# Graph attention with residual norm: GpSimd's h and u instructions in pieces of 256 columns, and the adjacency test on GpSimd

### What does this kernel compute?

```python
def edge_scores(h, a_k):
    return leaky_relu(einsum('bid,bjd->bij', h * a_k[:, 0], h), 0.2)
scores = where(adj == 1, edge_scores(x, a_0), -9e15)
scores = where(adj == 2, edge_scores(x, a_1), scores)   # 3, 4: a_2, a_3
x = layernorm(x + einsum('bij,bjd->bid', softmax(scores, -1), x))
```

### Which lines change?

Four GpSimd instructions of a batch, for u_hi, h_lo, u_sb and u_lo, are each given as four of 256 columns, with the semaphore on the last. The test of a batch goes from VectorE (five instructions) to GpSimd (six, with other operations for the same result), at the step after the same number of tiles, behind waits for the batch's last mask and exponential.

```diff
--- before.py
+++ after.py
...
 
     TURN, REST = 2, 11
     MIX, BACK, NORM, STORE = 6, 11, 15, 17
+    CHECK = 2
     END = G * (NG - 1) + STORE + 1
 
     LAST_G = NG - 1
...
         rstd = sb("rstd", [P, 2, G])
         negmean = sb("negmean", [P, 2, G])
         lifted = sb("lifted", [P, TB])
-        uniform = sb("uniform", [P, TB])
+        lowered = sb("lowered", [P, TB])
         uneven = sb("uneven", [P, TB])
         odd = sb("odd", [P, TB])
         warm = sb("warm", [P, 1])
...
             nc.gpsimd.affine_select(out=ident[:], in_=ident[:], compare_op=ALU.not_equal, fill=1.0, base=0,
                                     pattern=[[-1, P]], channel_multiplier=1).then_inc(consts_ready, 1)
 
+            pieces = [slice(c, c + PAIR) for c in range(0, N, PAIR)]
+
             def make_mask(r, t):
                 pool.wait_ge(adj_loaded[t // 2 % (RA // 2)], due(r, 16 * PERIOD // RA, 16 * (t // RA + 1)))
                 own_turn(pool, r, pool_turn)
...
 
                 pool.wait_ge(hT_ready, due(r, 2 * BATCHES, 2 * n + 2))
                 own_turn(pool, r, pool_turn)
-                nc.gpsimd.tensor_scalar(u_hi[:, n % 2], hT[:], a_sb[:, 0:1], 0.0, ALU.mult, ALU.add) \
-                    .then_inc(u_hi_ready, 1)
+                for c in pieces:
+                    ins = nc.gpsimd.tensor_scalar(u_hi[:, n % 2, c], hT[:, c], a_sb[:, 0:1], 0.0, ALU.mult, ALU.add)
+                ins.then_inc(u_hi_ready, 1)
 
             def split_low_h(r, n):
 
                 pool.wait_ge(h_hi_ready, due(r, BATCHES, n + 1))
-                nc.gpsimd.tensor_tensor(h_lo[:, n % 2], hT[:], h_hi[:, n % 2].bitcast(F32), ALU.subtract) \
-                    .then_inc(h_lo_ready, 1)
+                for c in pieces:
+                    ins = nc.gpsimd.tensor_tensor(h_lo[:, n % 2, c], hT[:, c], h_hi[:, n % 2, c].bitcast(F32),
+                                                  ALU.subtract)
+                ins.then_inc(h_lo_ready, 1)
 
             def split_late(r, g):
 
...
 
                     pool.wait_ge(u_lo_ready, due(r, BATCHES, n))
                 own_turn(pool, r, pool_turn)
-                nc.gpsimd.tensor_scalar(u_sb[:], hT[:], a_sb[:, 0:1], 0.0, ALU.mult, ALU.add).then_inc(u_ready, 1)
+                for c in pieces:
+                    ins = nc.gpsimd.tensor_scalar(u_sb[:, c], hT[:, c], a_sb[:, 0:1], 0.0, ALU.mult, ALU.add)
+                ins.then_inc(u_ready, 1)
                 pool.wait_ge(u_ready, due(r, BATCHES, n))
-                nc.gpsimd.tensor_tensor(u_lo[:, b], u_sb[:], u_hi[:, b].bitcast(F32), ALU.subtract) \
-                    .then_inc(u_lo_ready, 1)
+                for c in pieces:
+                    ins = nc.gpsimd.tensor_tensor(u_lo[:, b, c], u_sb[:, c], u_hi[:, b, c].bitcast(F32), ALU.subtract)
+                ins.then_inc(u_lo_ready, 1)
 
             def split_x(r, n):
 
...
                     .then_inc(norm_step, 1)
                 pool.wait_ge(norm_step, due(r, 3 * GROUPS, 3 * nth + 2))
                 nc.gpsimd.tensor_tensor(rstd[:, b, k], rstd[:, b, k], minus_half[:, k], ALU.pow).then_inc(norm_step, 1)
+
+            def check_batch(r, n):
+
+                c = n * TB % PERIOD
+                most, sums = negmax[:, c:c + TB], rowsum[:, c:c + TB]
+                pool.wait_ge(masked_ready, due(r, PERIOD, (n + 1) * TB))
+                pool.wait_ge(probs_ready, due(r, PERIOD, (n + 1) * TB))
+                own_turn(pool, r, pool_turn)
+                nc.gpsimd.tensor_scalar(lifted[:], most, -BIG / 2, 1.0, ALU.is_lt, ALU.mult).then_inc(odd_step, 1)
+                nc.gpsimd.tensor_scalar(lowered[:], most, BIG / 2, 1.0, ALU.is_gt, ALU.mult).then_inc(odd_step, 1)
+                nc.gpsimd.tensor_scalar(uneven[:], sums, float(N), 1.0, ALU.is_lt, ALU.mult).then_inc(odd_step, 1)
+                pool.wait_ge(odd_step, due(r, 6 * BATCHES, 6 * n + 3))
+                nc.gpsimd.tensor_tensor(uneven[:], uneven[:], lowered[:], ALU.mult).then_inc(odd_step, 1)
+                nc.gpsimd.tensor_tensor(odd[:], odd[:], lifted[:], ALU.add).then_inc(odd_step, 1)
+                pool.wait_ge(odd_step, due(r, 6 * BATCHES, 6 * n + 5))
+                nc.gpsimd.tensor_tensor(odd[:], odd[:], uneven[:], ALU.add).then_inc(odd_step, 1)
 
             def norm(r, g):
                 b = g % 2
...
                     split_late(r, g)
                 if (s - NORM) % G == 0 and s >= NORM and (s - NORM) // G < LAST_G - 1:
                     norm(r, (s - NORM) // G)
+                if s % TB == CHECK and TB <= s - CHECK <= T:
+                    check_batch(r, s // TB - 1)
 
             steps(pool, step)
 
...
                 own_turn(dve, r, dve_turn)
                 nc.vector.bn_aggr(moments[:, g % 2, k], stats[:, k]).then_inc(moments_ready, 1)
 
-            def check_batch(r, n):
-
-                c = n * TB % PERIOD
-                most, sums = negmax[:, c:c + TB], rowsum[:, c:c + TB]
-                nc.vector.tensor_scalar(lifted[:], most, -BIG / 2, None, ALU.is_lt)
-                nc.vector.tensor_scalar(uniform[:], sums, float(N), None, ALU.is_equal).then_inc(odd_step, 1)
-                dve.wait_ge(odd_step, due(r, 4 * BATCHES, 4 * n + 1))
-                nc.vector.scalar_tensor_tensor(out=uneven[:], in0=most, scalar=BIG / 2, in1=uniform[:],
-                                               op0=ALU.is_gt, op1=ALU.is_gt).then_inc(odd_step, 1)
-                dve.wait_ge(odd_step, due(r, 4 * BATCHES, 4 * n + 2))
-                nc.vector.tensor_tensor(odd[:], odd[:], lifted[:], ALU.max).then_inc(odd_step, 1)
-                dve.wait_ge(odd_step, due(r, 4 * BATCHES, 4 * n + 3))
-                nc.vector.tensor_tensor(odd[:], odd[:], uneven[:], ALU.max).then_inc(odd_step, 1)
-
             def low_u(b, cols):
                 return nc.vector.scalar_tensor_tensor(out=u_lo[:, b, cols], in0=hT[:, cols], scalar=a_sb[:, 0:1],
                                                       in1=u_hi[:, b, cols].bitcast(F32), op0=ALU.mult, op1=ALU.subtract)
...
                     split_low_probs(r, s - TURN)
                 if rest is not None:
                     find_moments(r, rest)
-                if s % TB == 2 and TB < s < T + TB:
-                    dve.wait_ge(probs_ready, due(r, PERIOD, s - 2))
-                    check_batch(r, s // TB - 1)
 
             steps(dve, step)
 
...
             norm_last(LAST_G, LAST_G + 1, range(2, G))
 
             dve.wait_ge(a_rest_loaded, 48)
-            dve.wait_ge(odd_step, 4 * B)
+            dve.wait_ge(odd_step, 6 * B)
             nc.vector.reduce_max(odd_rows[:], odd[:], AX.X).then_inc(odd_ready, 1)
             dve.wait_ge(counted, 1)
             nc.vector.tensor_copy(verdict[:], aux[0:1, 0:1]).then_inc(verdict_ready, 1)
```

### What did one profiled run look like?

One profiled execution on the slowest core, in us unless ns is written; L12 is line 12 of the kernel. 1 busy time (PEld: TensorE's weight loads), 2 busy tenths in 40 slices (PEclk: granted clock), 3 DMA queues, 4 the chain that ended last, 5 costly groups with the idle time before them and its releaser, 6 DMA issues.

```text
span 292.9 us, 5564 instructions
## 1 busy us (share of the span) xinstructions
PE 263.1 (90%) x1548; PEld 205.1 (70%) x1548; DVE 251.9 (86%) x632; ACT 206.4 (70%) x362; POOL 235.6 (80%) x256
## 2 busy tenths in 40 slices
PE   7595799989999899897999989898998999999990
PEld 6384587776778577685767757576785778787780
DVE  1749958999699969999699996999789998999775
ACT  3259879767887769675677768767696787878620
POOL 2489976986885989969898898969999999997454
PEclk9989999999999999999999999999999999999997
DMA  5998461744439461583508644194633756130103
GB/s 148 342 355 239 157 223 46 215 143 145 144 107 282 134 228 44 188 281 117 206 0 257 208 179 143 9 313 143 188 135 114 229 169 209 44 97 6 36 2 109
DMA packets 34422, 46.41 MB, mean 158 GB/s; under 512 B 1632, under 2 KB 26208, under 8 KB 34400
## 3 DMA queue, kind: packets, MB, share of 16 engines
q1 hardware_dynamic: 34400, 46.14, 48.8%
HBM read 41.95 MB, written 4.19 MB: 158 GB/s over the span
## 4 chain that ended last, share of the span: by engine, by line
PE 35%; DVE 27%; issue 19%; DMA 8%; ACT 4%; POOL 4%; SPq 1%; DVEq 1%; ACTq 0%; POOLq 0%
PE turned L569 8%; DVE masked L835 7%; PE S L541 7%; PE mix L596 6%; DVE leaky L812 6%; DVE probsT_lo L903 5%; DMA out_dram<-normed 4%; PE S L549 3%; PE turned L518 3%; DMA x_turn<-in_x_dram 3%; DVE masked L824 2%; ACT probs L741 2%; DVE y L861 2%; PE mix L604 2%; PE mix L602 2%
## 5 line engine op out<-in xcount | busy, mean ns | idle before, releaser
L741 ACT ACTIVATE probs<-masked,negmax 128x1024 f32<-128x1024 f32 x64 | 73.8, 1154 | 27.4 <-DVE negmax L835 27.1
L569 PE MATMUL turned<-ident,probs 128*128 128x128 f32 x512 | 78.4, 276 | 11.2 <-DVE probsT_lo L903 9.4
L364 POOL TENSOR_SCALAR adj_sb<-adj_sb 128x1024 f32<-128x1024 int32 x64 | 78.7, 1230 | 10.3 <-DMA adj_sb<-in_adj_dram 5.0
L569 PEld LDWEIGHTS turned<-ident,probs 128*128 128x128 f32 x512 | 58.9, 140 | 36.7 <-DVE probsT_lo L903 19.6
L835 DVE CUSTOM_DVE_ANT_0 masked<-leaky,adj_sb,oldmin 128x896 f32<-128x896 f32 (+6 forms) x56 | 71.9, 1284 | 1.3
L733 ACT COPY leaky<-S 128x1024 f32<-128x1024 f32 (+3 forms) x64 | 41.2, 644 | 26.7 <-PE S L549 16.1
L812 DVE SCALAR_TENSOR_TENSOR leaky<-S,leaky 128x1024 f32<-128x1024 f32 (+3 forms) x64 | 47.0, 734 | 13.2 <-ACT leaky L733 13.1
L903 DVE TENSOR_TENSOR probsT_lo<-turned,probsT_hi 128x512 fp32r<-128x512 f32 x64 | 43.8, 684 | 13.7 <-ACT probsT_hi L751 13.5
L596 PE MATMUL mix<-probsT,x_sb 128*128 128x512 f32 x90 | 44.6, 593 | 0.0
L751 ACT CAST probsT_hi<-turned 128x512 fp32r<-128x512 f32 x64 | 37.9, 592 | 6.7 <-PE turned L569 6.5
L824 DVE CUSTOM_DVE_ANT_0 masked<-S,adj_sb 128x128 f32<-128x128 f32 (+6 forms) x56 | 38.0, 678 | 0.0
(11 more groups left out here) (80 smaller groups left out, 434.0 us busy)
## 6 DMA issues: line engine op xcount, KB each, us to landing
adj_sb<-in_adj_dram SPq DMA_DIRECT2D x32, 1024.0 KB, 5.1
x_sb<-in_x_dram SPq DMA_DIRECT2D x8, 512.0 KB, 7.0
out_dram<-normed SPq DMA_DIRECT2D x15, 256.0 KB, 5.4
x_turn<-in_x_dram SPq DMA_DIRECT2D x7, 512.0 KB, 6.2
x_turn<-in_x_dram SPq DMA_DIRECT2D x2, 256.0 KB, 3.1
out_dram<-normed SPq DMA_DIRECT2D x2, 128.0 KB, 2.1
a_sb<-in_L_gnn_a_dram SPq DMA_DIRECT2D x4, 0.5 KB, 6.1
```

The lines of the kernel that those rows point to most:

```text
L364: nc.gpsimd.tensor_scalar(mask[:, t % RA], adj_sb[:, t % RA], -1.0, BIG, ALU.add, ALU.mult) \
L569: mm = nc.tensor.transpose(turned[:, half, k * P:(k + 1) * P], probs[:, t % 2, j * P:(j + 1) * P], ident[:])
L741: nc.scalar.activation(probs[:, t % 2], masked[:, t % 2], ACT.Exp, bias=negmax[:, c:c + 1], scale=-1.0, accum_out=rowsum[:, c:c + 1]).then ...
```

### How fast was the old version?

| | |
|---|---|
| median of 3 runs | 294.81 us (293.73 to 295.84) |
| profiled execution: own time, span | 295.01 us, 292.9 us |
| busy PE, DVE, POOL, ACT | 263.1 (90%), 251.9 (86%), 235.6 (80%), 206.4 (70%) us |
| instructions on DVE, POOL | 632, 256 |
| chain of waits, by engine | PE 35%, DVE 27%, issue 19%, DMA 8%, ACT 4%, POOL 4% |

### What was expected?

GpSimd was to become the bound: about 5 us of added work per batch against 4.5 us of slack, 0.5 us longer per batch, about 3 us over seven, giving 298 us, range 286 to 305.

### What happened to the run time?

The edit cost 5.4% of the run time.

The kernel became slower: 311.01 us median (309.16 to 312.21, 4 runs) against 295.14 us (293.73 to 295.84, 4 runs), a ratio of 1.0538 with a 95% interval of 1.0472 to 1.0605, some 16 us. The profiled execution took 312.21 us, its span 310.1 us.

A forecast was written before the change was run, and what follows sets the result against it.

The forecast's parts named there:

- The work added: GpSimd, per batch: twelve more instructions at 0.28 us, 3.4 us, and six for the test, 1.7 us: about 5 us.
- Stops of GpSimd for VectorE: GpSimd's h and u pieces still stop for VectorE, so not all slack can be used; no time given.
- The slack: GpSimd's waits for the store, moments and h_hi: 9.0 us in two batches, 4.5 us in one, not all usable.
- The step from work and slack to time: GpSimd: 5 us of work into 4.5 us of slack makes each batch 0.5 us longer, about 3 us over seven.
- The other way that the forecast named: GpSimd's queue keeps slack as norm waits shrink; half of VectorE's 2.5 us comes through: 286 us; faster by over 1% 0.30.
- VectorE's gain: VectorE, per batch: some 2.5 us, from h_lo pieces perhaps 1.1, u_lo about half as much, the test about 1 us.
- Where VectorE's gain was to be lost: VectorE's gain of some 2.5 us per batch turns into waits for masks and u_lo.

### Why was the prediction right in direction and wrong in size?

**The main cause.** GpSimd became the bound, as the forecast said it would, but by far more. Measured from the start of one batch's u_hi to another's, a batch took 34.84 us before, of which GpSimd waited 2.09 us for a store to land; after the change it takes 38.07 us and GpSimd waits for nobody. The change added 5.32 us of work to GpSimd per batch, 2.09 us went into that wait, and 3.23 us lengthened every batch. That was shown by taking work off: with the whole change and 1.87 us per batch of GpSimd's split of x into a high and a low part left out, the period fell by 2.05 us and the kernel was 2.3% slower than before instead of 5.4%.

**The work added: near, in part by luck.** The forecast was 5 us per batch, from 0.28 us for each additional instruction: 3.4 us for twelve more pieces and 1.7 us for the test. With the pieces alone GpSimd had 3.18 us more work per batch, with the test alone 2.30 us, with both 5.32 us (about 0.3 us of each is the wait for its own rstd that the store's wait had covered). But a piece cost less than 0.28 us. Where nothing was held up, u_hi went from 1.20 us (16.68 to 17.88 us) to 1.93 us (16.77 to 18.70 us), 0.24 us for each added instruction, and u_lo from 2.43 to 2.85 us, 0.14 us each; at these two prices twelve would cost an estimated 2.3 us. Stops of GpSimd for VectorE made up for it, which the forecast named but gave no time: in each of three steady batches after, one piece of h_lo took 1.45 to 1.56 us and the others some 0.73 us. In the test one instruction on eight columns took 0.78 to 0.90 us instead of 0.25.

**The slack: the step that failed.** The forecast set 4.5 us of GpSimd's waiting per batch ("4.5 us in one") against the added work, read from 70 to 140 us as a sum of idle time by releaser: 4.5 us for the store, 3.7 us for moments and 0.8 us for h_hi, halved. Half of that does not recur: the moments and h_hi waits stood at 70.94, 78.71 and 88.61 us and never came back in the loop. From 112 to 216 us only the wait for the store is left, 2.60, 1.80 and 1.88 us in three batches. With 2.09 us in place of 4.5, the same sum gives 5 - 2.09 = 2.9 us per batch instead of 0.5, which is close to the 3.23 us measured.

The step from work and slack to time was right, as the one batch shows that had the forecast's slack. Before, with the waits in brackets, and after:

```profile
75.64 1.11 POOL L371 TENSOR_SCALAR u_hi<-hT,a_sb 128x1024 fp32r<-128x1024 f32 x1
78.71 3.08 POOL L377 TENSOR_TENSOR h_lo<-hT,h_hi 128x1024 fp32r<-128x1024 f32 x1 [0.83 <-ACT h_hi L728]
92.08 1.74 POOL L443 TENSOR_SCALAR normed<-y,negmean,rstd 128x128 f32<-128x128 f32 x4 [1.90 <-DMA out_dram<-normed]
...
78.10 2.67 POOL L375 TENSOR_SCALAR u_hi<-hT,a_sb 128x256 fp32r<-128x256 f32 x4
```

With the 1.77 us for moments at 88.61 us, its waits come to 4.50 us. From this u_hi to the next it took 111.99 - 75.64 = 36.35 us before and 114.97 - 78.10 = 36.87 us after, 0.52 us more, as forecast for every batch; the three batches behind it lost 3.23 us each. Over the whole span the forecast had, in seven batches, 35 us of work against 31.5 us of slack. GpSimd's busy time rose by 33.9 us, 16.7 us of it went into time in which it had been idle, and 17.2 us into the span. The other way that the forecast named, that the waits of normed shrink and VectorE's gain comes through, failed too: they shrank to nothing and were too short.

**VectorE's gain: more than forecast, and worth nothing.** The forecast was 2.5 us per batch, 1.1 us of it from the masking of 896 columns. That masking fell from 2483 to 1399 ns over the whole kernel, 1.08 us, and in the three steady batches from some 3.19 us to 1.15, 1.15 and 1.46 us. The busy time per batch, in the stretches of the steady batches of the kernel before,

```profile
sum 104.51, PE 95.37 PEld 73.00 DVE 95.98 ACT 76.95 POOL 91.31; mean PE 31.79 PEld 24.33 DVE 31.99 ACT 25.65 POOL 30.44
```

and of two of them after it,

```profile
sum 76.46, PE 67.34 PEld 53.68 DVE 55.21 ACT 51.97 POOL 70.75; mean PE 33.67 PEld 26.84 DVE 27.61 ACT 25.99 POOL 35.37
```

fell by 4.4 us on VectorE (DVE, in the means) and rose by 4.9 us on GpSimd (POOL). VectorE waited instead: 42.9 us for ScalarE's high part of the probabilities, 13.5 us before. The masking of 896 columns that reads its scores in PSUM instead stayed at 1081 and 1082 ns. The Trainium skill says in SBUF — State Buffer, section "Who interferes with whom", that a VectorE instruction with two SBUF inputs contends with a GpSimd instruction that reads SBUF, and that the order of issue decides which of the two blocks. The trace agrees: before, the masking of 896 columns began 0.12 us behind a whole h_lo and took 3.18 us; after, it began 0.18 us ahead of the first piece of h_lo and took 1.15 us.

**Where VectorE's gain was to be lost: right, and interchangeable.** The forecast named waits for masks and for u_lo. The trace after shows 20.7 us of ScalarE waiting for u_lo before it overwrites hT, which reaches VectorE through TensorE, and 5.1 us of VectorE waiting for masks. With a second buffer of hT that 20.7 us vanished, 20.3 us of VectorE waiting for masks and 24.1 us of TensorE waiting for x_lo, the low part of x, took its place, and the time stayed (5.7% slower than before, against 5.4%).

**The two parts.** Alone, the test on GpSimd cost 0.7% (0.16 to 1.28) and the pieces 2.0% (1.1 to 2.9); together 5.4% (4.7 to 6.0). Each alone fills the same 2.09 us of waiting, and only the first filling is free.

### What carries over to other kernels?

Before work is given to an engine, read its waits batch by batch in the steady part of the loop; a sum of idle time over a stretch mixes in waits of the first batches that don't recur. Set the period against the engine's work without those waits (here 34.84 against 32.75 us): only the difference is free, it is free once, and all beyond it lengthens every turn of the loop. A wait that names one late result of a full engine is a symptom: take it away and another result of that engine is waited for.

### What did the runs show of the hardware?

Cutting a GpSimd instruction of 1024 columns in four cost unlike amounts by operation. From start to start and with no piece held up, u_hi (one input tensor) went from 1.20 us (16.68 to 17.88 us) to 1.93 us (16.77 to 18.70 us), 0.24 us for each of three added instructions; u_lo (two) went from 2.43 to 2.85 us, 0.14 us each. The forecast had 0.28 us for all, from an instruction on four columns. Why they differ was not tried.

Smaller GpSimd instructions also move the stop to the other side: from start to start h_lo went from 2.44 us (115.17 to 117.61) to 3.72 us (119.07 to 122.79). VectorE's masking of 896 columns, which before had begun behind h_lo and waited for it, now began just ahead of it at 118.89 us and ran 1.15 us, and the first piece of h_lo took 1.56 us where the next three took some 0.73 us. GpSimd waited for VectorE there, and GpSimd was the engine that had no time to wait.
